# A decoder layer on one Trainium2 core: where the first cross tile gets its rows, and in which order the last setup work is done

## The chip, the cores and the metric

The kernel runs on one core of a Trainium2 chip. The metric is the device time of one execution in microseconds (us), lower is better, given as a median over runs. TensorE (PE) multiplies, VectorE (DVE) and GpSimd (POOL) do elementwise work and reductions, ScalarE (ACT) applies functions and copies out of PSUM, and SyncE (SP) issues DMAs. Each engine works through its own queue in order; semaphores tie the queues together.

## The reference

```python
x = x + attn(layernorm(x), w_qkv, w_out)            # 16 heads of 16, causal, over 32 positions
x = x + xattn(layernorm(x), ctx, seg, W_kvc, W_dq, W_uq, W_qr, W_uk, W_kr, W_uv, W_o)
x = x + ffn(layernorm(x), weight, bias)             # ternary weights, rows quantised to 8 bits
```

x is 32 x 64 x 256 in float32. Self-attention runs over the first axis (32 positions) for each of 64 columns. Cross-attention runs over the 64 rows of each of the 32 batches, with 16 heads: queries q_c = x W_dq (96 wide), a part per head without rotation and a part with rotary embedding (64 wide); keys and values from kv_c = ctx W_kvc (64 wide). A key counts for a row only if its index is at most the row's id and at least the id less 8. The feed-forward layer is one 256 x 256 product.

## The kernel before, in words

The 2048 rows are handled in 16 tiles of 128 rows, twice. Phase A is self-attention: a tile is 4 columns with their 32 positions, and the tiles' results x1 (128 x 256, two buffers by parity) are stored to x1_dram in HBM. Phase B is cross-attention and feed-forward: a tile is two batches with their 64 rows, so tile 0 of phase B needs rows out of all 16 tiles of phase A. Both phases are software pipelines over a step number i from -2 to 19 (sweep, L77); in a step several tiles are at work, each in another stage. p is the parity of the step.

The order of work on every engine is written out by hand in step_a and step_b of each engine's block.

SyncE: step_a loads tiles of x and weights and stores x1 (store_x1, L365). After phase A it waits until all 16 stores have landed (L395) and then reads the tiles of phase B into xall (load_b, L398), tile 0 and tile 1 in step -2. In phase B it also issues swap_halves (four DMAs that exchange halves of the rotary part of the queries), spread_keys and spread_rows (copies of keys and key rows to the other partitions), and the stores of the result.

At the end of phase A come two kinds of setup for phase B. The first is eleven products of weights (product, L852, and product_out, L627): 0 to 2 are the ternary weights, the gamma row and the rotary key weights, 3 to 6 fold W_uq with W_uk into wq_latent, 7 to 10 fold W_uv with W_o into wvo, for head groups 1, 0, 3, 2. The operand W_o lies in wo, which is the space of qq (queries of phase B, two parities): groups 0 and 1 in parity 0's half, groups 2 and 3 in parity 1's. So products 7 and 8 have to be done before queries of tile 0 are written, and products 9 and 10 before those of tile 1. The second is keys: for four groups of four tiles, keys(g) on TensorE (L892, two passes of 512 columns in float32), keys_out(g) on ScalarE (L613, one copy and two of 32 partitions), rope_keys(g) on VectorE for g = 0 (L1229), on GpSimd for the rest (L491); then key_rows(g) (L902, four transposes) and key_rows_out(g) (L620, two copies).

For a tile t of phase B the order is: statistics (L1174, bn_stats and bn_aggr), inverse_root on GpSimd (L450), standardise (L1182, xh), transpose_x (L774), x_t on ScalarE (L551), q_c (L950) and its copy (L660), queries (L956): kind 0 is the rotary part in two groups of four heads, copied by rope_queries on VectorE (L1287) and finished by add_rope (L1297) after swap_halves; kind 1 is the latent part in two groups, copied by queries_latent_out on ScalarE (L681). Kind 1 of a group uses the PSUM bank of kind 0's group, and kind 0 of the next tile waits until that is copied. Then scores_b (L970, 128 small matmuls), mask_b and row_max on VectorE, submax on GpSimd (L290), exps on ScalarE (L563), sums and reciprocals on VectorE, normalise on GpSimd (L297), turn_p (L992), weigh_b (L1005), contexts (L665), project_b (L1035), and the feed-forward part.

Step -2 of TensorE transposes tile 0, step -1 makes its queries, step 0 makes its scores and the queries of tile 1, step 1 turns and weighs tile 0's probabilities and makes the scores of tile 1. The setup work that remains is set between: on TensorE keys(0) to keys(3) and key_rows(0) stand in phase A's last step (L938 to L941), product 7 in step -2, key_rows(1), product 8 and product 9 in step -1, product 10 and key_rows(2) in step 0, key_rows(3) in step 1. ScalarE's copies stand correspondingly, in step_b (L728), and keys_out(3) at the end of step -2. VectorE has visible() and rope_keys(0) (L1268, L1269) between the phases, ahead of the statistics of tile 0. In step 0 its order is rope_queries(1, 0), standardise(2), rope_queries(1, 1), mask_b(0), row_max(0), statistics(3), add_rope(1), sums(0), reciprocals(0). GpSimd has rope_keys(2) ahead of submax(0) in step 0.

Of the kernel before, what the change touches and what calls it, by code (L numbers as in the profile page):

```python
# [7 lines left out]
P = 128  # L8
E = 256
# [66 lines left out]

def sweep(step):  # L77


    for i in range(-2, NT + 4):  # L80
        step(i, i % 2)


def decoder_layer(nc, x, ctx_t, seg, w_qkv_t, w_out_t, w_kvc, w_kvc_t, w_dq, w_uq_t, w_qr,
                  w_uk_t, w_kr, w_uv_t, w_o, w_ff, b_ff, ident_c, causal_c, parity_c,
                  cos_c, sin_c, sin_q_c, kidx_c, x1_dram, out):
    with ExitStack() as ctx:
# [44 lines left out]
        wo = qq[:, :, :, :, :].rearrange("p a c h t -> p (a c h t)").rearrange("p (h e) -> p h e", h=H)  # L132
# [68 lines left out]
        hr = sb("hr", [P, 2, E])  # L201
        hc = sb("hc", [P, 2, E])
        xq = sb("xq", [P, 2, E], BF16)
        xqt = sb("xqt", [P, 2, KT, P], BF16)
        ffs = sb("ffs", [P, 2, E])
        res = sb("res", [P, 2, E])
# [12 lines left out]
        x1_out = [sem(f"x1_out{p}") for p in range(2)]  # L219
        x1_in = [sem(f"x1_in{p}") for p in range(2)]  # L220
# [86 lines left out]
        product_kinds = [("ternary", 0), ("gamma", 0), ("keys", 0)] + [("queries", g) for g in range(4)] + [("values", g) for g in (1, 0, 3, 2)]  # L307

        product_turns = {(NT - 1, 0): range(0, 3), (NT - 1, 1): (3, 4), (NT, 1): (5, 6)}
        block = ctx.enter_context(nc.Block())  # L310

        @block.sync
        def _(eng):
# [24 lines left out]
            wo_heads, wo_parts = w_o.rearrange("p (g h) e -> g p h e", g=4), wo.rearrange("p (g h) e -> p g h e", g=4)  # L338

            def load_weights(i):  # L340
# [21 lines left out]
                if 11 <= i < 15:  # L362
                    eng.dma_start(wo_parts[:, i - 11, :, :], wo_heads[i - 11]).then_inc(in_wo, 16)
# [53 lines left out]
            def step_b(i, p):  # L417
                if i == -2:
                    load_b(0, p)
# [123 lines left out]
        def _(eng):  # L543
# [44 lines left out]
            def step_a(i, p):  # L588
# [138 lines left out]

            def step_b(i, p):  # L728
                if i >= NT - 1:
                    step_end(i, p)  # L730
                    return
                if i == -1:
                    key_rows_out(1)
                    product_out(8)
# [9 lines left out]
                if i == -2:  # L744
                    key_rows_out(0)
                if i == 0:
                    product_out(10)
# [10 lines left out]
                if i == -2:  # L758
                    product_out(7)
                    keys_out(3)  # L760
                if i == -1:
                    product_out(9)
                if i == 0:
                    key_rows_out(2)
# [8 lines left out]
        def _(eng):  # L773
# [78 lines left out]
            def product(n, heads_of=range(4)):  # L852
# [29 lines left out]
                else:  # L882
                    if n == 7:
                        eng.wait_ge(in_wo, 16 * 4)
                    for h in heads_of:
                        c = 64 * (h % 2 ^ h // 2)
                        final = eng.matmul(dst[c:c + KVC, (h // 2) * E:(h // 2 + 1) * E], wuv_t[:, 4 * g + h, :], wo[:, 4 * g + h, :],
                                          start=True, stop=True)
# [27 lines left out]
            def step_a(i, p):  # L916
# [170 lines left out]

            def step_b(i, p):
                if i >= NT - 1:
# [3 lines left out]
                first = i == 0  # L1093
                if live(i + 1):
                    queries(i + 1, 1 - p, 0, (0, 1))
                if live(i) and not first:
                    scores_b(i, p)
                if i == -1:
                    key_rows(1)
                    product(8)  # L1100
                if first:
                    scores_b(i, p)
                if i == 1:
                    key_rows(3)
                if live(i - 1):
                    turn_p(i - 1, 1 - p, 0)
                    turn_p(i - 1, 1 - p, 1)
                if live(i + 2):
                    transpose_x(i + 2, p, b_xh, c_x2, i - 1, b_t, b_xt_ps)
                if i == -2:  # L1110
                    product(7, range(2))
                if first:
                    product(10)
                if live(i + 1):
                    queries(i + 1, 1 - p, 1, (0,))
                if live(i - 1):
                    weigh_b(i - 1, 1 - p)
# [5 lines left out]
                if i == -2:  # L1123
                    product(7, range(2, 4))
                if i == -1:
                    product(9)
                if first:
                    key_rows(2)


                if live(i - 1):
                    project_b(i - 1, 1 - p, range(HP // 2))
                if live(i - 2):
                    turn_quantised(i - 2, p)
                if live(i - 1):
                    project_b(i - 1, 1 - p, range(HP // 2, HP))
# [7 lines left out]
        def _(eng):  # L1144
# [228 lines left out]
            def step_b(i, p):  # L1373
# [4 lines left out]
                if i == -2:  # L1378
                    statistics(0, p, xall[:, 0, :], x1_in[p], nth(0, p), stat, mv, b_stat, b_mean, b_xh)
# [7 lines left out]
                if live(i + 2) and i != -1:  # L1387
# [7 lines left out]
                if live(i):  # L1395
                    mask_b(i, p)
                    row_max(i, p, N, b_masked, b_max)
                if live(i + 3):
                    statistics(i + 3, 1 - p, xall[:, i + 3, :], x1_in[1 - p], nth(i + 3, 1 - p), stat, mv, b_stat, b_mean, b_xh)
# [65 lines left out]
```

## Time and profile before

| | us |
|---|---|
| median of 3 runs | 347.32 |
| lowest, highest | 346.38, 348.71 |
| the profiled execution | 347.17 |
| its span, first to last instruction | 345.3 |
| PE busy | 317.9 (92%) |
| DVE busy | 279.8 (81%) |
| ACT busy | 171.7 (50%) |
| POOL busy | 174.9 (51%) |

The span is what the profile's times count from; 1.9 us of the execution lie around it. Busy times are sums over the whole span; phase A takes about its first third, the cross steps from about 154 us on are alike, and the last 15 us run out with one tile after another. The rows further down are from the stretch between.

### The profile page before, as it was taken

How to read it: one execution, taken by the hardware profiler on the slowest of the kernel's cores; microseconds unless marked ns; L12 is line 12 of the kernel's file. 1: busy time of each engine (PE TensorE's matmuls, PEld its weight loads, DVE VectorE, ACT ScalarE, POOL GpSimd, SP SyncE). 2: the span in 40 equal slices, each digit the busy share in tenths (PEclk: the TensorE clock that was granted, in tenths of full speed). 3: DMA queues.
4: the chain of work that ended last, by engine and by line, in shares of the span. 5: the costliest groups of instructions: out<-in, count | busy, mean ns of one | idle time of the engine just before them, and what ended most of it. 6: DMA issues, size and time to landing. Idle time of an engine off the chain costs nothing.

```text
span 345.3 us, 13316 instructions
## 1 busy us (share of the span) xinstructions
PE 317.9 (92%) x5476; PEld 266.6 (77%) x5476; DVE 279.8 (81%) x581; ACT 171.7 (50%) x391; POOL 174.9 (51%) x224
## 2 busy tenths in 40 slices
PE   8989799998999989899999999999999999999671
PEld 8777587776877468788888888898998898887450
DVE  1499778786866447889989999999999999997954
ACT  1666456564654763446246337436535634733441
POOL 1354354444434064786555565655746656464532
PEclk9999999999999999999999999999999999999995
DMA  4540643534431234444223213123303311320000
GB/s 133 138 106 4 159 133 113 160 118 143 123 93 37 62 84 107 102 93 101 50 71 93 46 50 94 42 55 95 93 6 89 93 35 47 79 63 18 16 18 30
DMA packets 21804, 27.55 MB, mean 80 GB/s; under 512 B 7472, under 2 KB 17264, under 8 KB 21744
## 3 DMA queue, kind: packets, MB, share of 16 engines
q1 hardware_dynamic: 21312, 26.61, 29.4%
q8 instruction: 44, 0.72, 0.8%
q10 hardware_dynamic: 432, 0.09, 0.1%
q14 instruction: 16, 0.13, 0.1%
HBM read 12.53 MB, written 4.19 MB: 48 GB/s over the span
## 4 chain that ended last, share of the span: by engine, by line
PE 62%; DVE 15%; issue 8%; DMA 6%; POOL 4%; ACT 3%; SPq 0%; DVEq 0%; POOLq 0%; ACTq 0%
PE bank L966 15%; PE bank L1044 15%; PE quad L987 8%; DMA xall<-x 5%; PE quad L1017 4%; PE quad L1001 4%; PE bank L786 3%; PE bank L953 3%; DVE xh L1185 2%; PE bank L849 2%; POOL sd L294 2%; DVE rs L1202 2%; PE quad L822 2%; PE bank L778 2%; PE quad L838 1%
## 5 line engine op out<-in xcount | busy, mean ns | idle before, releaser
L301 POOL TENSOR_TENSOR pn<-pe,ri 128x512 f32<-128x512 f32 (+1 forms) x32 | 46.4, 1451 | 51.6 <-DVE ri L1206 51.6
L294 POOL TENSOR_TENSOR sd<-sm,mx 128x512 f32<-128x512 f32 (+1 forms) x32 | 46.5, 1452 | 38.3 <-DVE mx L1198 38.1
L1044 PE MATMUL bank<-wvo,kx 128*128 128x256 f32 x256 | 61.3, 387 | 1.9 <-ACT kx L668 1.6
L1044 PEld LDWEIGHTS bank<-wvo,kx 128*128 128x128 f32 x256 | 46.3, 190 | 8.1 <-ACT kx L668 2.3
L689 ACT ACTIVATE hsq<-late 128x256 f32<-128x256 f32 x16 | 6.7, 417 | 65.3 <-DVE late L1185 65.3
L585 ACT ACTIVATE kx<-bank,parity 128x256 f32<-128x256 f32 x64 | 25.1, 476 | 26.1 <-PE bank L786 26.1
L987 PE MATMUL quad<-kall,qq 64*64 64x64 f32 x2048 | 34.1, 220 | 1.3 <-issue 1.2
L987 PEld LDWEIGHTS quad<-kall,qq 64*64 64x64 f32 x2048 | 31.7, 135 | 3.6 <-issue 1.9
L966 PE MATMUL bank<-qct,wq_latent 96*128 96x128 f32 x256 | 34.0, 276 | 0.0
L786 PE MATMUL bank<-xt,wqkv 128*128 128x128 f32 x256 | 32.8, 281 | 0.5 <-ACT xt L554 0.5
L1202 DVE TENSOR_REDUCE rs<-pe 128x16 f32<-128x512 f32 (+2 forms) x33 | 30.2, 914 | 3.6 <-ACT pe L566 3.4
L786 PEld LDWEIGHTS bank<-xt,wqkv 128*128 128x128 f32 x256 | 29.8, 191 | 3.8 <-issue 2.2
L453 POOL TENSOR_TENSOR ve<-mv,ln_eps 128x1 f32<-128x1 f32 x48 | 11.6, 242 | 40.4 <-DVE mv L1180 40.4
L966 PEld LDWEIGHTS bank<-qct,wq_latent 96*128 96x128 f32 x256 | 31.1, 192 | 0.8 <-issue 0.8
L1198 DVE TENSOR_REDUCE mx<-sm 128x16 f32<-128x512 f32 (+2 forms) x33 | 30.7, 929 | 1.1
L966 PE MATMUL bank<-qct,wq_rope 96*128 96x128 f32 x256 | 31.5, 276 | 0.0
L966 PEld LDWEIGHTS bank<-qct,wq_rope 96*128 96x128 f32 x256 | 29.9, 192 | 1.0 <-ACT qct L663 0.4
L566 ACT ACTIVATE pe<-sd 128x512 f32<-128x512 f32 (+1 forms) x33 | 27.4, 829 | 6.3 <-POOL sd L294 6.3
L455 POOL TENSOR_TENSOR rstd<-ve,neg_half 128x1 f32<-128x1 f32 x48 | 27.1, 564 | 3.8
L1294 DVE TENSOR_TENSOR q_sin<-bank,sin_q 128x512 f32<-128x512 f32 x32 | 22.0, 686 | 3.0 <-PE bank L966 3.0
L1300 DVE TENSOR_TENSOR qq<-qq,q_sw 128x1024 f32<-128x1024 f32 x16 | 20.6, 1286 | 4.5 <-DMA q_sw<-q_sin 4.5
L658 ACT ACTIVATE pt<-quad 128x512 f32<-128x512 f32 x32 | 17.4, 594 | 11.7 <-PE quad L1001 11.6
(125 smaller groups left out, 614.2 us busy)
## 6 DMA issues: line engine op xcount, KB each, us to landing
q_sw<-q_sin SPq DMA_DIRECT2D x64, 128.0 KB, 2.3
xall<-x SPq DMA_DIRECT2D x16, 128.0 KB
x_dram<-x SPq DMA_DIRECT2D x16, 128.0 KB
qq<-w_o SPq DMA_DIRECT2D x4, 512.0 KB, 5.5
xall<-x_dram SPq DMA_DIRECT2D x16, 128.0 KB, 2.4
out<-res SPq DMA_DIRECT2D x16, 128.0 KB, 2.1
kall<-kall SPq DMA_DIRECT2D x8, 128.0 KB, 2.3
wqkv<-w_qkv_t SPq DMA_DIRECT2D x3, 256.0 KB, 5.2
```

Source lines behind the costliest of these rows:

```text
L294: eng.tensor_tensor(heads_in(sd, p, width, half), heads_in(sm, p, width, half), mx[:, p, some, None].to_broadcast([P, some.stop - some.sta ...
L301: eng.tensor_tensor(heads_in(pn, p, width, half), heads_in(pe, p, width, half), ri[:, p, some, None].to_broadcast([P, some.stop - some.sta ...
L455: eng.tensor_tensor(rt[:, p, :], vet[:, p, :], neg_half[:, :], ALU.pow).then_inc(done, 1)
L566: eng.activation(heads_in(pe, p, width, half), heads_in(sd, p, width, half), ACT.Exp, scale=scale).then_inc(done, 1)
L585: final = eng.activation(kx[:, p, :, j, :], a_kp, ACT.Copy, scale=parity[:, 2 + j:3 + j])
L786: final = eng.matmul(dst[:, f, :], wqkv[:, k, (f0 + f) * P:(f0 + f + 1) * P], xt[:, p, k, :], start=k == 0, stop=k == KT - 1)
L966: final = eng.matmul(bank[g][:, h * P:(h + 1) * P], w[:, 4 * g + h, :], qct[:, p, :], start=True, stop=True)
L987: final = eng.matmul(quad[64 * b:64 * b + 64, 2 + s, N * h:N * h + N], qq[rows[s], p, part, h, 64 * b:64 * b + 64], kall[rows[s], s ^ part ...
L1044: final = eng.matmul(b_y, ctxo[:, p, h, :], wvo[:, h, :], start=h == 0, stop=h == HP - 1)
L1198: eng.tensor_reduce(mx[:, p, half_heads(half)], heads_in(sm, p, width, half), AX.X, ALU.max).then_inc(done, 1)
L1202: eng.tensor_reduce(rs[:, p, half_heads(half)], heads_in(pe, p, width, half), AX.X, ALU.add).then_inc(done, 1)
L1294: eng.tensor_tensor(dst.rearrange("p h (b q) -> p (h b) q", b=BPT), src, table[:, None, :].to_broadcast([P, HP, N]), ALU.mult).then_inc(do ...
```

## The change

Rows of the first cross tile: tile 0 of xall is no longer read back after all stores. In step NT of phase A, SyncE waits for the stores of tiles 0 to 13 and reads the 60 rows of each of the two batches that these hold; the last 4 rows of each batch, which tiles 14 and 15 hold, are taken from x1 in SBUF by four small DMAs (take_rows), three of them issued by SyncE and one by ScalarE (tile 15, batch 1), ahead of its squared_window. All six count on a semaphore first_in, on which the statistics of tile 0 wait. The stores stay.

Order: keys(3), key_rows(0) and key_rows(1), products 9 and 10 and their copies move to later places in steps -1 and 0, on TensorE and ScalarE; SyncE's spread_rows(0) moves to step 0; on VectorE standardise(2) moves behind row_max(0).

Place: half of W_o (groups 2 and 3) is loaded into a tensor tail, whose space belonged to hr, hc, ffs and res. Products 9 and 10 take groups 2 and 3 in this order.

```diff
+def loaded(t, p):
+    return nth(t, p) - 16 * (p == 0)
...
-        wo = qq[:, :, :, :, :].rearrange("p a c h t -> p (a c h t)").rearrange("p (h e) -> p h e", h=H)
+        tail = sb("tail", [P, 4, 2, E])
+        hr, hc, ffs, res = (tail[:, i, :, :] for i in range(4))
+        wo_in = [qq[:, 0, :, :, :].rearrange("p c h t -> p (c h t)").rearrange("p (g h e) -> p g h e", g=2, h=4),
+                 tail[:, :, :, :].rearrange("p i a e -> p (i a e)").rearrange("p (g h e) -> p g h e", g=2, h=4)]
...
-        product_kinds = ... + [("values", g) for g in (1, 0, 3, 2)]
+        product_kinds = ... + [("values", g) for g in (1, 0, 2, 3)]
+        def take_rows(eng, t, p, b):
+            eng.wait_ge(a_x1, t + 1)
+            eng.dma_start(xall[N * b + NPT * t:N * b + NPT * t + NPT, 0, :], x1[b:P:L, p, :]).then_inc(first_in, 16)
...
@@ sync, step_a
                 load_weights(i)
+                if i == NT:
+                    for q in range(2):
+                        eng.wait_ge(x1_out[q], 16 * (NT // 2 - 1))
+                    for b in range(BPT):
+                        eng.dma_start(xall[N * b:N * b + N - 2 * NPT, 0, :], x1_dram[b, 0:N - 2 * NPT, :]).then_inc(first_in, 16)
                 for t, parity_t in self_finished(i, p):
+                    if last(t):
+                        take_rows(eng, t, parity_t, 0)
                     store_x1(t, parity_t)
+                if i == NT:
+                    for b in range(BPT):
+                        take_rows(eng, NT - 2, 0, b)
@@ sync, step_b
-                if i == -2:
-                    load_b(0, p)
...
                 if i == -1:
-                    spread_rows(0)
                     spread_keys(1)
                 if i == 0:
+                    spread_rows(0)
                     spread_rows(1)
@@ scalar, step_a
                 if i == NT + 1:
+                    take_rows(eng, NT - 1, 1, 1)
                     squared_window()
@@ scalar
+            def step_begin(i, p):
+                if i == -2:
+                    x_t(0, p, b_xt_ps, b_qc_ps, b_xt, b_t)
+                    q_c(0, p)
+                    product_out(7)
+                if i == -1:
+                    keys_out(3)
+                    product_out(8)
+                    x_t(1, p, b_xt_ps, b_qc_ps, b_xt, b_t)
+                    queries_latent_out(0, 1 - p, 0)
+                    q_c(1, p)
+                    queries_latent_out(0, 1 - p, 1)
+                if i == 0:
+                    key_rows_out(0)
+                    product_out(9)
+                    key_rows_out(1)
+                    queries_latent_out(1, 1 - p, 0)
+                    product_out(10)
+                    x_t(2, p, b_xt_ps, b_qc_ps, b_xt, b_t)
+                    queries_latent_out(1, 1 - p, 1)
+                    q_c(2, p)
+                    key_rows_out(2)
+                    exps(0, p, N, CROSS_SCALE, b_diff, b_norm, b_exp)
@@ tensor, step_a
                 if i == NT + 1:
-                    for g in range(NG):
+                    for g in range(NG - 1):
                         keys(g)
-                    key_rows(0)
@@ tensor
+            def step_begin(i, p):
+                if i == -2:
+                    transpose_x(0, p, b_xh, c_x2, 0, b_t, b_xt_ps)
+                    product(7, range(2))
+                    q_c(0, p)
+                    product(7, range(2, 4))
+                if i == -1:
+                    queries(0, 1 - p, 0, (0, 1))
+                    keys(3)
+                    product(8)
+                    transpose_x(1, p, b_xh, c_x2, 0, b_t, b_xt_ps)
+                    queries(0, 1 - p, 1, (0,))
+                    q_c(1, p)
+                    queries(0, 1 - p, 1, (1,))
+                if i == 0:
+                    queries(1, 1 - p, 0, (0, 1))
+                    scores_b(0, p)
+                    key_rows(0)
+                    product(9)
+                    key_rows(1)
+                    queries(1, 1 - p, 1, (0,))
+                    product(10)
+                    transpose_x(2, p, b_xh, c_x2, 0, b_t, b_xt_ps)
+                    queries(1, 1 - p, 1, (1,))
+                    q_c(2, p)
+                    key_rows(2)
@@ vector, step_b
                 if i == -2:
-                    statistics(0, p, xall[:, 0, :], x1_in[p], nth(0, p), ...)
+                    statistics(0, p, xall[:, 0, :], first_in, 16 * 3 * BPT, ...)
...
-                if live(i + 2) and i != -1:
+                if live(i + 2) and i not in (-1, 0):
                     standardise(i + 2, ...)
...
                     row_max(i, p, N, b_masked, b_max)
+                if i == 0:
+                    standardise(i + 2, ...)
```

On TensorE and ScalarE, step_b calls step_begin for steps -2 to 0; from step 1 on both orders are as before.

## Rows read from the trace of the kernel before

**Rows 1.** Engines by stretch, one full cross step: start:end, length, busy (x instructions), clock.

```profile
154.00:166.40 12.40, 12.40 (x212) 10.96 (x210) 11.40 (x25) 6.07 (x13) 6.66 (x9) 1.00 0.38 86
```

**Rows 2.** Chain of waits at the self-to-cross boundary: start us, us, what.

```profile
117.16 1.94 DMA xall<-x_dram
```

**Rows 3.** Timeline, DVE, boundary and steps 0, 1: start us, us, operation.

```profile
113.41 0.42 DVE L1217 TENSOR_TENSOR x<-bank,xall 128x256 f32<-128x256 f32 x1 [1.30 <-PE bank L849]
...
118.29 0.69 DVE L1237 TENSOR_TENSOR kall<-kall,k_swap 64x512 f32<-64x512 f32 x1
119.12 0.43 DVE L1177 BATCH_NORM_STATS2 stat<-xall 128x6 f32<-128x256 f32 x1
...
133.61 1.47 DVE L1185 TENSOR_SCALAR xh<-xall,mv,rstd 128x256 f32<-128x256 f32 x1
...
136.20 1.21 DVE L1276 TENSOR_TENSOR sm<-quad,window 128x1024 f32<-128x1024 f32 x1
...
150.33 2.15 DVE L1300 TENSOR_TENSOR qq<-qq,q_sw 128x1024 f32<-128x1024 f32 x1 [0.68 <-DMA q_sw<-q_sin]
```

**Rows 4.** Timeline, PE, from the last key group to weigh_b(0).

```profile
118.36 1.88 PE L899 MATMUL quad<-pn,wk 128*128 128x512 f32 x4
...
121.43 0.41 PE L778 MATMUL bank<-ident,xh 128*128 128x128 f32 x2 [0.80 <-DVE xh L1185]
...
125.92 1.08 PE L887 MATMUL quad<-qq,st 128*64 128x256 f32 x8
127.60 0.44 PE L778 MATMUL bank<-ident,xh 128*128 128x128 f32 x2 [0.60 <-DVE xh L1185]
...
128.77 0.60 PE L953 MATMUL bank<-xt,wdq 128*96 128x128 f32 x4
...
131.21 2.05 PE L966 MATMUL bank<-qct,wq_rope 96*128 96x128 f32 x16
133.19 2.10 PE L987 MATMUL quad<-kall,qq 64*64 64x64 f32 x128
...
139.02 0.46 PE L909 MATMUL bank<-ident,kall 64*128 64x64 f32 x4
...
147.99 1.09 PE L1017 MATMUL quad<-pt,kvn 64*64 64x256 f32 x16 [0.48 <-DVE sm L1276]
```

**Rows 5.** Timeline, ACT, boundary to step 0.

```profile
112.77 1.04 ACT L645 ACTIVATE window<-window 128x1024 f32<-128x1024 f32 x1
115.13 0.60 ACT L615 ACTIVATE kall<-quad 128x512 f32<-128x512 f32 x1 [1.31 <-PE quad L899]
...
124.76 1.19 ACT L617 ACTIVATE pt<-quad 32x512 f32<-32x512 f32 x2
...
128.07 0.38 ACT L554 ACTIVATE xt<-bank 128x256 f32<-128x256 f32 x1 [0.42 <-PE bank L778]
...
131.33 0.60 ACT L641 ACTIVATE wvo<-quad 128x512 f32<-128x512 f32 x1 [0.43 <-PE quad L887]
...
137.79 0.60 ACT L684 ACTIVATE qq<-bank 128x512 f32<-128x512 f32 x1 [0.47 <-PE bank L966]
...
139.62 0.76 ACT L624 ACTIVATE kvn<-bank 64x256 f32<-64x256 f32 x2
140.68 1.06 ACT L566 ACTIVATE pe<-sd 128x1024 f32<-128x1024 f32 x1 [0.30 <-POOL sd L294]
```

**Rows 6.** Timeline, the DMA issues on ACT's queue at the start.

```profile
1.62 0.65 ACTq L546 DMA_DIRECT2D causal<-causal_c  x1
```

**Rows 7.** Timeline, POOL, step 0.

```profile
133.65 1.28 POOL L499 TENSOR_TENSOR pt<-pt,sin_t 64x512 f32<-64x512 f32 x1
...
138.74 1.90 POOL L294 TENSOR_TENSOR sd<-sm,mx 128x1024 f32<-128x1024 f32 x1 [2.46 <-DVE mx L1198]
```

**Rows 8.** Timeline, PE, the last wait of the kernel.

```profile
340.67 0.37 PE L1055 MATMUL bank<-ident_b,xq 128*128 128x128 bf16 x2 [4.97 <-DVE xq L1329]
```

**Rows 9.** Engines and clock in a stretch of that wait.

```profile
337.50:338.00 0.50, 0.00 (x0) 0.00 (x0) 0.10 (x1) 0.15 (x1) 0.20 (x1) 0.64 0.00 0
```

More of the change, by code:

```diff
@@ L302, in normalise @@
                               ri[:, p, some, None].to_broadcast([P, some.stop - some.start, width]), ALU.mult).then_inc(done, 1)
-        product_kinds = [("ternary", 0), ("gamma", 0), ("keys", 0)] + [("queries", g) for g in range(4)] + [("values", g) for g in (1, 0, 3, 2)]
+        product_kinds = [("ternary", 0), ("gamma", 0), ("keys", 0)] + [("queries", g) for g in range(4)] + [("values", g) for g in (1, 0, 2, 3)]
         product_turns = {(NT - 1, 0): range(0, 3), (NT - 1, 1): (3, 4), (NT, 1): (5, 6)}
+        def take_rows(eng, t, p, b):
+            eng.wait_ge(a_x1, t + 1)
+            eng.dma_start(xall[N * b + NPT * t:N * b + NPT * t + NPT, 0, :], x1[b:P:L, p, :]).then_inc(first_in, 16)
         block = ctx.enter_context(nc.Block())
@@ L757, in step_b @@
                     queries_latent_out(i + 1, 1 - p, 1)
[L758 to L764, printed above, removed]
                 if live(i):
@@ L1091, in step_b @@
                     return
-                first = i == 0
                 if live(i + 1):
                     queries(i + 1, 1 - p, 0, (0, 1))
[L1096 to L1102, printed above, removed]
+                scores_b(i, p)
                 if i == 1:
                     key_rows(3)
-                if live(i - 1):
-                    turn_p(i - 1, 1 - p, 0)
-                    turn_p(i - 1, 1 - p, 1)
+                turn_p(i - 1, 1 - p, 0)
+                turn_p(i - 1, 1 - p, 1)
                 if live(i + 2):
                     transpose_x(i + 2, p, b_xh, c_x2, i - 1, b_t, b_xt_ps)
[L1110 to L1113, printed above, removed]
                 if live(i + 1):
                     queries(i + 1, 1 - p, 1, (0,))
-                if live(i - 1):
-                    weigh_b(i - 1, 1 - p)
+                weigh_b(i - 1, 1 - p)
                 if live(i + 2):
@@ L1121, in step_b @@
                     queries(i + 1, 1 - p, 1, (1,))
[L1123 to L1132, printed above, removed]
+                project_b(i - 1, 1 - p, range(HP // 2))
                 if live(i - 2):
                     turn_quantised(i - 2, p)
-                if live(i - 1):
-                    project_b(i - 1, 1 - p, range(HP // 2, HP))
+                project_b(i - 1, 1 - p, range(HP // 2, HP))
                 if live(i - 2):
@@ L1378, in step_b @@
                 if i == -2:
-                    statistics(0, p, xall[:, 0, :], x1_in[p], nth(0, p), stat, mv, b_stat, b_mean, b_xh)
+                    statistics(0, p, xall[:, 0, :], first_in, 16 * 3 * BPT, stat, mv, b_stat, b_mean, b_xh)
                 if live(i - 2):
@@ L1397, in step_b @@
                     row_max(i, p, N, b_masked, b_max)
+                if i == 0:
+                    standardise(i + 2, p, xall[:, i + 2, :], mv, rstd, xh, b_rstd, b_xt_ps, i + 1, b_xh)
                 if live(i + 3):
-                    statistics(i + 3, 1 - p, xall[:, i + 3, :], x1_in[1 - p], nth(i + 3, 1 - p), stat, mv, b_stat, b_mean, b_xh)
+                    statistics(i + 3, 1 - p, xall[:, i + 3, :], x1_in[1 - p], loaded(i + 3, 1 - p), stat, mv, b_stat, b_mean, b_xh)
                 if live(i - 2):
```

24 lines of the change are left out of this document (10 added, 14 removed).

## The prediction

> **What bounds the kernel now.** I read the table of engines by stretch first, then the chain of waits around the place where self-attention ends and cross-attention begins, then the timelines of the four engines there. In a full cross step TensorE is busy 12.40 of 12.40 us and VectorE 11.40 [rows 1]: from step 2 on the kernel is a TensorE queue with no room in it, so whatever makes that queue start later or earlier comes out at the end one for one, and the same work done ahead of it costs nothing if it fills idle time. So one instant has to be found: when weigh_b(0) in step 1 can start. In the kernel before that is 147.99, and it waited 0.48 us, last for VectorE's masked scores of tile 1 (L1276) [rows 4]. All TensorE work that the change moves lies ahead of this point in both kernels; it has to be done by then, but its order decides the wait.
>
> The wait runs back so: mask of tile 1, the rotation and standardising in front of it on VectorE, sums and reciprocals of tile 0, exps(0) on ScalarE. exps(0) starts at 140.68, 0.30 us after ScalarE's last work, released by GpSimd's subtraction, which began at 138.74 and took 1.90 [rows 5, 7]. From exps(0) to weigh_b(0) are 147.99 - 140.68 = 7.31 us, a chain of softmax work that the change leaves as it is.
>
> **Part 1, the first tile's rows.** Before, tile 0 is read back in 1.94 us from 117.16, and lands at 119.10 [rows 2]; bn_stats of it starts at 119.12. But VectorE has only just finished rope_keys(0) there: its last operation ran from 118.29 for 0.69, to 118.98 [rows 3], and it stands ahead of the statistics in VectorE's queue, unchanged. So two microseconds of earlier data are worth at most 119.12 - 118.98 = 0.14 us. Against it stands the new issue on ScalarE: it waits for the last residual, at 113.41 + 0.42 = 113.83 [rows 3], and sits ahead of the squared window, which ran at 112.77 for 1.04, and so of keys_out(0), which started at 115.13 [rows 5]. An issue on ScalarE's queue took up to 0.65 us [rows 6]: 113.83 + 0.65 + 1.04 = 115.5, so keys_out(0), and through it rope_keys(0), come up to 0.4 us late. Net between -0.14 and +0.3; I take 0. SyncE gets five more issues and gives up one: four of them fall before 113.8, where it waits for residuals; take_rows of tile 15 delays the last store and tile 1's read by about 0.6 us, to some 120.4, still ahead of tile 1's statistics, which follow xh(0). Rows that pass from SBUF to SBUF I bound between the 1.94 of this read [rows 2] and twice that: landed by 118.3, before 118.98. Waiting for seven stores of each parity is over before tile 14's residual. Cost 0 for all of it; if the cover failed, each microsecond beyond 118.98 would be one microsecond.
>
> **Part 2, key group 3 and key_rows(0) leave the boundary.** Before, keys(3) ran from 118.36 for 1.88 and key_rows(0) for some 0.46 behind it [rows 4]. TensorE then still idled 0.80 us for xh(0), whose transpose started at 121.43 [rows 4]. So taking 2.3 us away in front of a wait makes the wait 2.9 us and gains nothing: step -1 starts at the same instant. Their place was free; they are now to be paid elsewhere.
>
> **Part 3, step -1.** rope(0), the rotary half of the queries, ends near 125.5 as before. Before, key_rows(1) and product(8) (1.08 at 125.92) followed and tile 1's transpose waited 0.60 us for xh, to 127.60 [rows 4]. Now keys(3) runs 125.5 to 127.4, product(8) to 128.3, the transpose (0.44) to 128.7: TensorE itself is 0.6 late. ScalarE is later still, because keys_out(3) stands before x_t(1): 0.60 + 1.19 us [rows 5] makes 129.2, product_out(8) 0.60 makes 129.8, x_t 0.38 makes 130.2, where it started at 128.07 before [rows 5]. q_c(1) (0.60, some 0.5 to the next start) ends at 130.7, the second latent group (2.05 for two, which with the next start at 133.19 is 0.99 each [rows 4]) at 131.7, its copy (0.60) at 132.3. rope(1) starts at 131.6 where it was 131.21 [rows 4], although product(9) is no longer ahead of it; scores_b(0) follows at 133.6 instead of 133.19. Before, the scores show no wait behind rope(1) [rows 4], so tile 0's rotated queries were there by 133.19, and nothing ahead of them moves. So this part costs 0.4 at the scores.
>
> **Part 4, step 0.** The mask of tile 0 began at 136.20 before [rows 3], late because standardise(2) stood ahead of it: 1.47 us for an operation over 256 columns (the residual over as many takes 0.42 [rows 3]), waiting behind GpSimd's rope_keys(2) (133.65 for 1.28 [rows 3, 7]). With standardise(2) behind the maximum, the mask starts when the scores end, 133.6 + 2.1 = 135.7, and GpSimd's subtraction at 138.74 - 0.5 = 138.2, ending 140.1. That is the gain of the change, 0.5 us. It is not used: exps(0) stands on ScalarE behind key_rows_out(2), the last of TensorE's step. From the end of the scores at 135.6: key_rows(0) 0.4, product(9) 1.0, key_rows(1) 0.4, latent group 1.0, product(10) 1.0, transpose 0.4, latent group 1.0, q_c 0.5, key_rows(2) 0.4, sum 6.1 us [rows 4] with an overlap of 0.1 taken off each, so 141.7, and the copy of the key rows 0.76 [rows 5] makes 142.45. exps(0) starts there, against 140.68: +1.8 us. ScalarE's other copies between (0.60 each [rows 5]) fit between TensorE's steps. That before key_rows(2) started at 139.02 and its copy at 139.62 shows that this queue order was just hidden behind the subtraction; its cover is gone.
>
> From exps(0) on the old 7.31 us follow, 142.45 + 7.3 = 149.75 for weigh_b(0), if nothing else moves. VectorE's add_rope(1) sits ahead of sums(0), which now starts 1.8 us later, while its input comes no later. rope_keys(3) follows GpSimd's normalisation in both. TensorE ends rope(2) at 143.7 and the scores of tile 1 at 145.8; VectorE masks them at about 149.7 - 1.2 = 148.5 (1.21 for the mask [rows 3]).
>
> **Part 5, the weights' new place.** Same four loads of the same size; products 9 and 10 swap only which they read. 0 us. It is what makes the order of part 3 legal.
>
> **Sum.** 0 (rows) + 0 (idle grown) + 1.75 (exps(0) late) = +1.75 us. The profiled execution has 347.17 us (span 345.3 and 1.9 around it), 0.15 below the median of 347.32: 347.17 + 1.75 = 348.9. This term's own bounds: hand-overs that overlap a little better give +1.0, ones that add 0.1 us at each of nine steps +2.6; so 348.2 to 349.8.
>
> **Contention, weighed.** standardise(2) now starts as the maximum ends, 0.1 us before GpSimd's subtraction. The rows show both engines taking turns: besides the 1.47 above, add_rope at 150.33 took 2.15 [rows 3]. I take VectorE as first, since its queue needs no semaphore from another engine, and pay nothing. The Trainium skill, GPSIMD Engine Reference, section Specifications, says that GpSimd's SBUF interfaces are shared with VectorE and contended by its two-port modes and by operations with two SBUF inputs. By that rule the first to come decides, and the two rows agree with it.
>
> **The rivals.** (a) GpSimd wins that race: xh(2) waits for the subtraction, to 140.1 + 0.4 = 140.5, the transpose slips from 139.45 to 140.6, all behind it by 1.1: +2.9 us, 350.0. For it: the two rows of turns. Against: start order. (b) The other side: TensorE and ScalarE get through step 0's list quicker than the old step's spacing says, so that exps(0) is released by GpSimd at 140.2, and the gain of part 4 comes through: -0.5, with the 0.14 of part 1 -0.65: 346.5. It decides where the 6.9 us from the scores' end to exps(0) shrink to 4.6, or the scores start over 1.8 us earlier. Against: TensorE's own 6.1 us are its busy time. (c) The clock. The wait for xh(0) grows from 0.8 to 2.9 us. At the kernel's end TensorE waited 4.97 us before 340.67, from 335.70 on, and the granted clock had come to 0.64 in the mean of 337.50 to 338.00 [rows 8, 9], two microseconds into the wait: falling from 2.4 to 1.2 GHz. Ahead of that wait it had worked little, here it works without a break. If it fell, some 4 us of work from 121.4 could take up to twice as long; I take +2 on top: 350.9. The Trainium skill, TensorE: Matmul & The Clock Gate, section What's actually happening, says that an idle TensorE is throttled to the lower clock until it has been active again. By that rule the longer wait is a risk that the kernel before didn't run; no row here shows a fall within the kernel's body. (d) That the change doesn't do what it says, in part, is inside the forecast: early rows wait for VectorE.
>
> **How the numbers follow.** Forecast 0.62, (a) 0.12, (b) 0.18, (c) 0.08. The likeliest gives 348.9, its own range 347.8 to 350.0 with the spread of medians. Medians of this kernel spread from 346.38 to 348.71; with it (b) reaches to 346.0 and (a) to 350.8, so the range is 346.0 to 350.8, leaving out most of (c) and the tail of (b). About 1% is what a measurement of this kernel can tell from no change: 343.8 and 350.8 are its edges. Faster by over 1% needs (b) and more, 0.04; slower by over 1% is (c), part of (a), 0.10; within 0.86.
>
> **What would show it.** Right: first bn_stats in cross within 0.3 us of 119.12; TensorE idle near 2.9 us ahead of xh(0)'s transpose, clock 1.00; ScalarE's x_t(1) near 129.8; scores_b(0) near 133.6; mask(0) near 135.7; exps(0) near 142.4, released by TensorE's key rows and not by GpSimd; weigh_b(0) near 149.7; later steps still 12.4 us apart. Wrong: exps(0) released by the subtraction before 141; statistics(0) at 117; a clock under 1 around 121; a weigh_b(0) whose wait ends on another engine; steps that have slack and take the delay in.

## The result, and the profile after

| | before | after |
|---|---|---|
| median | 347.64 | 353.62 |
| lowest, highest | 346.38, 348.71 | 351.68, 356.19 |
| the profiled execution | 347.17 | 355.10 |
| its span | 345.3 | 353.2 |
| mean granted clock of the span | 0.989 | 0.972 |

The changed kernel is slower: ratio 1.0187, 95% interval 1.0146 to 1.0228. The forecast was +1.75 us; the medians say +6.0 and the two profiled executions +7.93. A ratio leaves out executions more than 1.5% above the fastest of their kernel (one in run 4, five in run 5, each time those with the lowest mean granted clocks, 0.972 and less), while the medians below are over all executions.

All marks of the boundary, here and in the experiments, are read from one profiled execution of each kernel and counted from the end of self-attention's last residual (the L1217 row of [rows 3], 113.83 before, 113.59 after), so that what happened earlier drops out.

| us from the last residual to the start of | before | after |
|---|---|---|
| keys_out(0), ScalarE | 1.30 | 2.38 |
| statistics of tile 0, VectorE | 5.29 | 6.24 |
| rope(0), TensorE | 9.72 | 12.34 |
| scores_b(0), TensorE | 19.36 | 25.26 |
| mask_b(0), VectorE | 22.37 | 27.49 |
| exps(0), ScalarE | 26.85 | 34.16 |
| weigh_b(0), TensorE | 34.16 | 41.47 |
| project_b(0), TensorE | 36.64 | 43.95 |

The boundary costs 43.95 - 36.64 = 7.31 us. The last residual itself came 0.24 earlier, and 0.86 is added in the last tiles: 7.31 - 0.24 + 0.86 = 7.93. From exps(0) to weigh_b(0) are 7.31 us before and 7.31 after: that part of the forecast held to the hundredth. (That this length equals the loss is chance.)

TensorE in the changed kernel, timeline, answering to [rows 4] (keys(2) is the first row, the transpose of tile 0 the second, then q_c, rope(0), keys(3), scores_b(0), key_rows(2), weigh_b(0)):

```profile
116.40 1.88 PE L933 MATMUL quad<-pe,wk 128*128 128x512 f32 x4
122.14 0.66 PE L812 MATMUL bank<-ident,xh 128*128 128x128 f32 x2 [3.85 <-DVE xh L1227]
...
123.78 1.17 PE L986 MATMUL bank<-xt,wdq 128*96 128x128 f32 x4
...
125.93 3.79 PE L999 MATMUL bank<-qct,wq_rope 96*128 96x128 f32 x16
129.51 3.21 PE L933 MATMUL quad<-pn,wk 128*128 128x512 f32 x4
...
138.85 2.10 PE L1020 MATMUL quad<-kall,qq 64*64 64x64 f32 x128
...
146.47 0.46 PE L943 MATMUL bank<-ident,kall 64*128 64x64 f32 x4
...
155.06 1.09 PE L1050 MATMUL quad<-pt,kvn 64*64 64x256 f32 x16 [0.47 <-DVE sm L1318]
```

The wait in front of xh(0)'s transpose is 3.85 us. Behind it rope(0) takes 3.79 us where the same sixteen records took 2.05 [rows 4], and keys(3) 3.21 where it took 1.88. Durations that nearly double without more work point at the clock. Engines and granted clock by stretch (start:end, length, busy of PE, PEld, DVE, ACT, POOL with instructions, clock, DMA share, GB/s) of the same execution:

```profile
120.00:121.00 1.00, 0.00 (x0) 0.00 (x0) 0.43 (x2) 0.98 (x3) 0.20 (x2) 1.00 0.00 0
121.00:122.00 1.00, 0.00 (x0) 0.00 (x0) 0.42 (x2) 0.39 (x1) 0.54 (x1) 0.97 0.45 139
122.00:123.00 1.00, 0.86 (x4) 0.56 (x6) 0.50 (x2) 0.17 (x1) 0.20 (x2) 0.50 0.89 231
...
126.00:128.00 2.00, 2.00 (x10) 2.00 (x10) 0.00 (x0) 0.60 (x1) 1.48 (x2) 0.50 0.04 8
...
131.00:132.00 1.00, 1.00 (x2) 0.34 (x1) 0.85 (x4) 0.00 (x0) 0.00 (x0) 0.50 0.32 74
132.00:133.00 1.00, 1.00 (x6) 0.28 (x6) 0.03 (x1) 0.24 (x1) 0.74 (x2) 0.91 0.88 201
...
330.00:334.00 4.00, 3.66 (x10) 2.98 (x11) 3.63 (x11) 1.21 (x3) 2.92 (x4) 0.57 0.01 2
```

The clock is 1.00 at 120 to 121, with TensorE idle since about 118.3, then 0.50: 1.2 GHz instead of 2.4, and back at 132 to 133. Some ten microseconds of the boundary ran at half clock. The last of these rows shows a second stretch near the end; project_b in it took 5.30 us where it takes 3.72 at full clock:

```profile
330.34 5.30 PE L1077 MATMUL bank<-wvo,kx 128*128 128x256 f32 x16 [1.59 <-ACT kx L689]
```

ScalarE, timeline, answering to [rows 5, 6] (ACTq is its DMA queue, SPq that of SyncE): the new issue on its queue, the squared window, keys_out(0), the last copies of keys_out(3), x_t(1), key_rows_out(2), exps(0):

```profile
113.63 1.33 ACTq L319 DMA_DIRECT2D xall<-x  x1
115.00 1.06 ACT L666 ACTIVATE window<-window 128x1024 f32<-128x1024 f32 x1 [2.38 <-issue]
115.97 0.58 ACT L636 ACTIVATE kall<-quad 128x512 f32<-128x512 f32 x1
...
133.37 1.19 ACT L638 ACTIVATE pt<-quad 32x512 f32<-32x512 f32 x2
...
135.07 0.38 ACT L574 ACTIVATE xt<-bank 128x256 f32<-128x256 f32 x1
...
146.96 0.77 ACT L645 ACTIVATE kvn<-bank 64x256 f32<-64x256 f32 x2
147.75 1.06 ACT L586 ACTIVATE pe<-sd 128x1024 f32<-128x1024 f32 x1
```

The issue took 1.33 us, twice the dearest issue on that queue before [rows 6], and the window starts right behind it. SyncE's issue of the other batch's four rows, of the same shape, took 0.50 at the same moment:

```profile
113.62 0.50 SPq L319 DMA_DIRECT2D xall<-x  x1
```

VectorE, answering to [rows 3] (the last operation of rope_keys(0), the statistics of tile 0, mask_b(0), standardise(2)), and GpSimd's subtraction, answering to [rows 7]:

```profile
119.11 0.69 DVE L1279 TENSOR_TENSOR kall<-kall,k_swap 64x512 f32<-64x512 f32 x1
119.83 0.43 DVE L1219 BATCH_NORM_STATS2 stat<-xall 128x6 f32<-128x256 f32 x1
...
141.08 1.22 DVE L1318 TENSOR_TENSOR sm<-quad,window 128x1024 f32<-128x1024 f32 x1 [0.59 <-PE quad L1020]
...
143.48 0.41 DVE L1227 TENSOR_SCALAR xh<-xall,mv,rstd 128x256 f32<-128x256 f32 x1
```

```profile
143.64 2.00 POOL L300 TENSOR_TENSOR sd<-sm,mx 128x1024 f32<-128x1024 f32 x1 [3.58 <-DVE mx L1240]
```

The statistics start on the heels of rope_keys(0), not of the rows, which had no part in any wait. standardise(2) went ahead of GpSimd's subtraction in 0.41 us, as forecast, so rival (a) did not come. The subtraction ended at 145.64, exps(0) started at 147.75, behind key_rows_out(2) and with no wait on GpSimd in its row.

### The profile page after: what moved, and what is told of

Read it like the earlier page. It is cut to its first block, busy times and chain, and to the rows that moved or that the text cites. A ratio compares the mean times of both kernels' runs of the same rounds, so it can differ in the third digit from the quotient of the medians.

```text
span 353.2 us, 13322 instructions
## 1 busy us (share of the span) xinstructions
PE 323.6 (92%) x5476; PEld 269.9 (76%) x5476; DVE 279.5 (79%) x581; ACT 171.4 (49%) x391; POOL 174.7 (49%) x224
## 4 chain that ended last, share of the span: by engine, by line
PE 66%; DVE 12%; issue 7%; DMA 5%; ACT 5%; POOL 3%; ACTq 0%; SPq 0%; DVEq 0%; POOLq 0%
PE bank L999 16%; PE bank L1077 16%; PE quad L1020 9%; DMA xall<-x 5%; PE quad L1050 4%; PE quad L1034 4%; PE bank L820 3%; PE bank L986 3%; PE bank L883 2%; DVE xh L1227 2%; PE quad L856 2%; PE bank L812 2%; DVE rs L1244 1%; PE quad L872 1%; POOL sd L300 1%
## 5 line engine op out<-in xcount | busy, mean ns | idle before, releaser
L1077 PE MATMUL bank<-wvo,kx 128*128 128x256 f32 x256 | 62.9, 394 | 1.9 <-ACT kx L689 1.6
L1077 PEld LDWEIGHTS bank<-wvo,kx 128*128 128x128 f32 x256 | 47.5, 195 | 8.5 <-ACT kx L689 2.3
L999 PE MATMUL bank<-qct,wq_rope 96*128 96x128 f32 x256 | 33.2, 285 | 0.0
L999 PEld LDWEIGHTS bank<-qct,wq_rope 96*128 96x128 f32 x256 | 31.6, 201 | 1.1 <-ACT qct L684 0.9
```

The source lines that it names most:

```text
L999: final = eng.matmul(bank[g][:, h * P:(h + 1) * P], w[:, 4 * g + h, :], qct[:, p, :], start=True, stop=True)
L1077: final = eng.matmul(b_y, ctxo[:, p, h, :], wvo[:, h, :], start=h == 0, stop=h == HP - 1)
```

## The experiments

**1. The wait filled.** Is it the clock?

```diff
                     for g in range(NG - 1):
                         keys(g)
+                    for n in range(12):
+                        eng.matmul(quad[:, 3, 0:P], ones[:, :], ones[:, :], start=True, stop=True)
```

> The changed kernel with twelve idle matmuls of ones (into a part of quad that is overwritten later) behind keys(2), so that TensorE works through most of its wait for xh(0). They add nothing to any result. Theory (the longer wait lets the clock fall to 1.2 GHz, and the work behind it pays some 4.5 us): granted clock 1.00 from 118 to 136 us, rope(0) 2.05 us instead of 3.79, keys(3) 1.88 instead of 3.21, weigh_b(0) near 150.6 instead of 155.06, time some 4.5 us below the changed kernel, near 349.5. Rival (the order of work and the issue on ScalarE are the cause, the clock a side effect in one profile): time within 1 us of the changed kernel.

Measured 350.50 us (349.16 to 352.92), ratio 1.0077 (1.0043 to 1.0111); project_b(0) at 39.25 instead of 43.95. TensorE, the filling matmuls, the transpose, rope(0), keys(3):

```profile
119.66 2.84 PE L976 MATMUL quad<-ones 128*128 128x128 f32 x24
123.67 0.41 PE L812 MATMUL bank<-ident,xh 128*128 128x128 f32 x2 [1.18 <-DVE xh L1229]
...
125.78 2.05 PE L1001 MATMUL bank<-qct,wq_rope 96*128 96x128 f32 x16
127.67 1.88 PE L933 MATMUL quad<-pn,wk 128*128 128x512 f32 x4
```

rope(0) is back at 2.05 and keys(3) at 1.88. The same kernel with 2.84 us of useless work in it reaches project_b(0) 4.70 us earlier. In this pair of executions the clock is the largest part of the loss.

**2. All rows issued by SyncE.**

```diff
                     if last(t):
                         take_rows(eng, t, parity_t, 0)
+                        take_rows(eng, t, parity_t, 1)
...
-                    take_rows(eng, NT - 1, 1, 1)
                     squared_window()
```

> The changed kernel with the last rows of batch 1 issued by SyncE too, behind those of batch 0, instead of by ScalarE ahead of its squared window. Theory (the issue takes 1.33 us of ScalarE's queue and comes out whole behind keys_out(0) and rope_keys(0)): statistics of tile 0 0.7 to 0.95 us earlier, near 118.9, TensorE's wait 0.7 shorter at 3.1 us, which may or may not let the clock fall; with the clock still falling the time is 0.7 to 1 us lower, near 352.7, without it near 348.5. Rival (ScalarE's delay is hidden): statistics near 119.8 still, same time.

Measured 352.50 (350.11 to 355.06), ratio 1.0112 (1.0076 to 1.0149). The statistics are at 5.18, 1.06 earlier than after the change and 0.11 earlier than before it. TensorE, the transpose of tile 0 and rope(0):

```profile
121.22 0.41 PE L812 MATMUL bank<-ident,xh 128*128 128x128 f32 x2 [2.79 <-DVE xh L1227]
...
124.55 2.36 PE L999 MATMUL bank<-qct,wq_rope 96*128 96x128 f32 x16
```

TensorE waited 2.79 us, and in the profiled execution the clock fell again, for a shorter stretch (0.50 from 122 to 125 us): project_b(0) at 39.73. A second microsecond of the loss is the issue on ScalarE, and the whole worth of the early rows is the 0.11.

**3. Both.** The edits of experiments 1 and 2 together.

> The changed kernel with both edits: the wait filled with twelve matmuls (nine tenths of it) and all rows issued by SyncE. What is left of the change is the order of the work. Theory: clock 1.00, statistics near 118.9, scores_b(0) 0.4 us and exps(0) 1.8 us later against the kernel before, time 1.5 to 2 us above the kernel before, near 349.2. Rival (the order itself costs nothing once the clock holds): within 0.5 us of the kernel before. Rival (the order costs more than counted): 3 us or more above.

Measured 349.26 (347.52 to 352.44), ratio 1.0039 (0.9999 to 1.0079); by the times alone what is left can't quite be told from zero. In the profile project_b(0) is at 38.19, exps(0) at 28.40 against 26.85: +1.55, which with the 0.11 of the early rows makes 1.66 us for the order of the work. scores_b(0) stood at 19.50, 0.14 late and not 0.4; the rest arose behind the scores.

**4. The rows alone, in the order of before.** The diff is the change's lines for rows on SyncE, ScalarE (take_rows ahead of squared_window) and VectorE, on the kernel before.

> The kernel before with the rows of the first tile alone changed (five issues by SyncE, one by ScalarE), its order of work and the place of the output weights untouched. Theory (the read back was never ahead of rope_keys(0), and the issue on ScalarE costs): statistics of tile 0 0.7 us later than before, TensorE waits for xh(0) about 1.5 us instead of 0.8, clock 1.00, time 0.7 us above the kernel before, near 348.2. Rival (early rows gain): statistics near 117, time 1 us or more below.

Measured 350.27 (348.41 to 354.25), ratio 1.0063 (1.0027 to 1.0100). The statistics came 0.95 us later, as the theory of the issue has it, but "clock 1.00" was wrong. TensorE, key_rows(0), the transpose of tile 0 and q_c, and the stretches:

```profile
120.66 0.46 PE L930 MATMUL bank<-ident,kall 64*128 64x64 f32 x4
122.86 0.41 PE L799 MATMUL bank<-ident,xh 128*128 128x128 f32 x2 [1.75 <-DVE xh L1206]
...
124.13 1.17 PE L974 MATMUL bank<-xt,wdq 128*96 128x128 f32 x4
```

```profile
118.00:122.00 4.00, 3.11 (x11) 1.26 (x9) 2.59 (x5) 3.90 (x7) 0.47 (x2) 1.00 0.13 34
122.00:126.00 4.00, 3.14 (x14) 1.52 (x14) 0.93 (x3) 1.41 (x5) 2.57 (x5) 0.67 0.40 98
126.00:130.00 4.00, 3.96 (x30) 2.89 (x28) 2.30 (x4) 3.02 (x6) 2.22 (x2) 0.90 0.01 4
```

The wait was 1.75 us here, and the clock fell all the same: project_b(0) at 39.10, 2.46 late, of which 0.95 is the issue and the remaining 1.51 I put down to the clock. So the early rows alone, as the change takes them, already lose.

**5 and 6. The wait alone.** The kernel before with a longer wait for xh(0) and nothing else, without and with filling (the two last lines of the diff are in the second kernel only; dst stands for a flat view of the tile).

```diff
                     statistics(0, p, xall[:, 0, :], x1_in[p], nth(0, p), stat, mv, b_stat, b_mean, b_xh)
+                    for dst in (hr, ffs, res, hc, hsq):
+                        eng.tensor_tensor(dst, window[:, 0:NT // 2, :], window[:, NT // 2:NT, :], ALU.add)
...
                     key_rows(0)
+                    for n in range(10):
+                        eng.matmul(bank[3][:, 3 * P:4 * P], ones[:, :], ones[:, :], start=True, stop=True)
```

> The kernel before with five additions on VectorE between the statistics and the standardising of tile 0; they write five spaces that are not read until they are written again, and change no result. TensorE's wait for xh(0), 0.8 us before, becomes about 2.8 us, as long as in the changed kernel without its issue on ScalarE; the order of the work is that of before. Theory (the wait itself lets the clock fall): weigh_b(0), counted from the last residual of self-attention, 2.0 us later for the wait and 1.5 to 4.5 us later for work at 1.2 GHz; time 3.5 to 6.5 us above the kernel before. Rival (only the delay counts, the clock falls because of something else in the change): 2.0 us above.

> The same, with ten matmuls of ones behind key_rows(0), into columns of a bank that are overwritten later, so that TensorE works through all but half a microsecond of the longer wait. Theory: the clock holds at 2.4 GHz and what is left is the delay alone, 2.0 us above the kernel before. Rival (filling does nothing): the same time as without it.

Without filling 352.91 (347.93 to 356.40), with it 350.50 (348.88 to 352.47). The ten executions without filling had mean clocks from 0.991 down to 0.959, those with it from 0.991 to 0.982. In the unfilled kernel's profiled execution the clock happened to hold, with a wait of 2.72 us (key_rows(0), transpose, rope(0)):

```profile
119.12 0.46 PE L909 MATMUL bank<-ident,kall 64*128 64x64 f32 x4
122.31 0.41 PE L778 MATMUL bank<-ident,xh 128*128 128x128 f32 x2 [2.72 <-DVE xh L1185]
...
124.42 2.05 PE L966 MATMUL bank<-qct,wq_rope 96*128 96x128 f32 x16
```

There project_b(0) is at 38.58, 1.94 late: the delay and nothing else. So the wait does not make the clock fall each time. What the runs without filling show is how widely they scatter: in five of the ten the mean clock is 0.972 or less, while none of the 35 executions of the kernel before is under 0.979 and none with filling under 0.982; their median is 2.4 us above that with filling, the dearest 5.9. That the longer wait makes the fall possible and filling takes the risk away is argued from these clocks and not shown: no trace says where in the five the clock fell, and the ratios, which leave these five out, are 1.0060 (1.0019 to 1.0101) without filling and 1.0086 (1.0055 to 1.0117) with it, so by them filling gains nothing here. That the filled median stands 2.95 above the kernel before, where project_b(0) shows 2.21, was not followed up.

**7. exps(0) ahead of the last copies**, on the kernel of experiment 3.

```diff
                     x_t(2, p, b_xt_ps, b_qc_ps, b_xt, b_t)
+                    exps(0, p, N, CROSS_SCALE, b_diff, b_norm, b_exp)
                     queries_latent_out(1, 1 - p, 1)
                     q_c(2, p)
                     key_rows_out(2)
-                    exps(0, p, N, CROSS_SCALE, b_diff, b_norm, b_exp)
```

> The changed kernel with TensorE's wait filled and all rows issued by SyncE (as in the run with both), and exps(0) on ScalarE moved up from behind key_rows_out(2) to directly behind x_t(2). Theory (the order costs because exps(0) stands behind the filled queue): counted from the last residual of self-attention, exps(0) starts at 26.3 us instead of 28.4, and weigh_b(0) at 33.6 instead of 35.7; time 2 us below the run with both and about 0.5 below the kernel before. Rival (the later scores and the later queries of tile 2 bind as well): less than 1 us gained on the run with both.

Measured 348.45 (346.61 to 349.45), ratio 1.0020 (0.9992 to 1.0049). exps(0) is at 26.33, as expected, but weigh_b(0) at 34.62 and not 33.6: of 2.07 us at exps(0), 1.09 arrive at weigh_b(0). The cause of the lateness was named rightly, and a second bound lay 1 us behind it. TensorE, rope(2) and weigh_b(0):

```profile
142.82 2.05 PE L1001 MATMUL bank<-qct,wq_rope 96*128 96x128 f32 x16 [0.50 <-ACT qct L684]
...
149.35 1.09 PE L1052 MATMUL quad<-pt,kvn 64*64 64x256 f32 x16
```

weigh_b(0) no longer waits for VectorE's masked scores, and from rope(2) to project_b(0) the chain of waits holds nothing but TensorE: what binds then is the amount of work on TensorE, to which the change added keys(3) in step -1 and key_rows(0) in step 0.

**8. The statistics ahead of rope_keys(0)**, on the kernel of experiment 7, with four filling matmuls instead of twelve.

```diff
             visible()
+            statistics(0, 0, xall[:, 0, :], first_in, 16 * 3 * BPT, stat, mv, b_stat, b_mean, b_xh)
             rope_keys(0)
```

> The last kernel with the statistics of tile 0 moved ahead of rope_keys(0) on VectorE, and four filling matmuls instead of twelve since the wait is shorter. Theory (the early rows were of no use because VectorE was busy with rope_keys(0)): counted from the last residual, statistics near 3.1 us instead of 5.2, the transpose of tile 0 near 6 instead of 7.5, rope(0) 1.2 us earlier, time about 1.2 us below the kernel with exps(0) moved and some 1.7 below the kernel before. Rival (the rows land later than 5 us, or ScalarE's keys_out(2) holds the copy of tile 0 back): same time as without the move.

Measured 346.88 (345.34 to 350.12), ratio 0.9999 (0.9962 to 1.0035). The statistics start at 2.21, even earlier than thought, rope(0) at 8.39 instead of 9.60, project_b(0) at 35.90 instead of 37.11: 1.21 us come through whole. This is what the early rows are worth once VectorE can take them; read back, they would land only at 119.10 - 113.83 = 5.27 [rows 2, 3]. Against the kernel before the time is the same within the interval.

**9. keys(3) back into the wait**, on the kernel of experiment 8 without filling.

```diff
-                    for g in range(NG - 1):
+                    for g in range(NG):
                         keys(g)
...
                 if i == -1:
                     queries(0, 1 - p, 0, (0, 1))
-                    keys(3)
                     product(8)
```

> The changed kernel with all rows issued by SyncE, exps(0) directly behind x_t(2), the statistics of tile 0 ahead of rope_keys(0), no filling matmuls, and keys(3) on TensorE back at the end of self-attention (its copy stays in step -1, key_rows(0) in step 0). Theory (keys(3) is free work in the wait, and fills it): rope(0) at 8.4 us from the last residual as in the run with the statistics moved, clock 1.00 there, scores_b(0) near 17 instead of 18.3, the first project_b near 34.6 against 36.64 in the kernel before, time about 2 us below the kernel before, near 345.7. Rival (keys(3) delays the transpose of tile 0, or the rotated queries bind instead): first project_b at 35.9 or later, no gain on the run with the statistics moved.

Measured 345.84 (343.96 to 347.03), ratio 0.9946 (0.9919 to 0.9974): 1.7 us below the kernel before by medians and faster than both kernels. VectorE (statistics, rope_keys(0)'s last operation, xh(0)) and TensorE (keys(3), transpose of tile 0, rope(0), transpose of tile 1, scores_b(0)):

```profile
114.96 0.43 DVE L1218 BATCH_NORM_STATS2 stat<-xall 128x6 f32<-128x256 f32 x1 [1.50 <-DMA xall<-x]
...
117.23 0.69 DVE L1278 TENSOR_TENSOR kall<-kall,k_swap 64x512 f32<-64x512 f32 x1
117.96 0.41 DVE L1226 TENSOR_SCALAR xh<-xall,mv,rstd 128x256 f32<-128x256 f32 x1
```

```profile
117.28 1.88 PE L933 MATMUL quad<-pn,wk 128*128 128x512 f32 x4
118.99 0.38 PE L812 MATMUL bank<-ident,xh 128*128 128x128 f32 x2
...
121.14 2.05 PE L999 MATMUL bank<-qct,wq_rope 96*128 96x128 f32 x16
...
125.19 0.44 PE L812 MATMUL bank<-ident,xh 128*128 128x128 f32 x2 [0.99 <-DVE xh L1226]
...
129.86 2.10 PE L1020 MATMUL quad<-kall,qq 64*64 64x64 f32 x128 [0.16 <-issue]
```

keys(3) runs into the transpose with no wait between, rope(0) starts at 8.39 in spite of it, the scores at 17.11 and project_b(0) at 34.70, against 34.6 expected.

**10. The order alone**, rows read back as before.

> The changed kernel with the rows of tile 0 read back from HBM as before: the order of the work and the place of the output weights alone. Theory: statistics at 5.3 us from the last residual as before, TensorE waits 2.9 us for xh(0), the clock falls for a part of what follows (1.5 us as in the run with rows by SyncE, up to 4.7), exps(0) stands 1.7 us later through the order; first project_b 3 to 6 us later than before, time 3 to 6 us above the kernel before. Rival (the issue on ScalarE is what makes the wait long enough): clock 1.00 and 1.7 us above.

Measured 351.32 (348.63 to 353.38), ratio 1.0098 (1.0065 to 1.0132). TensorE, transpose of tile 0, rope(0), keys(3):

```profile
121.07 0.41 PE L802 MATMUL bank<-ident,xh 128*128 128x128 f32 x2 [3.04 <-DVE xh L1217]
...
123.75 3.78 PE L989 MATMUL bank<-qct,wq_rope 96*128 96x128 f32 x16
127.33 2.84 PE L923 MATMUL quad<-pn,wk 128*128 128x512 f32 x4
```

The clock falls here too, with no issue on ScalarE in the kernel: taking keys(3) and key_rows(0) out of the boundary is enough. project_b(0) is at 41.66; less the order's 1.66 and 0.14 for later statistics, 3.22 us are the clock's.

## Why the prediction was wrong

The steps, each with what it measured at project_b(0):

| part | forecast | measured | from |
|---|---|---|---|
| early rows, tile 0 | -0.14 at most | -0.11 | run 2 or 3 against before |
| the issue on ScalarE | 0 to +0.3, taken with the row above as 0 | +1.06 | run 1 less run 3 |
| idle from keys(3) and key_rows(0), and the clock in it | 0, clock a rival | +4.70 | after less run 1 |
| order of steps -1 and 0 | +1.75 | +1.66 | run 3, less the early rows |
| sum | +1.75 | +7.31 | |

The measured column adds up by its making, since each row is a difference of neighbouring kernels, and each is from one profiled execution of a kernel. The row that depends on it most is the clock's: 4.70 us with the issue on ScalarE in the kernel, 39.73 - 38.19 = 1.54 without it (run 2 less run 3), 3.22 in run 10. The medians come near the issue and the order, and put the clock lower: 353.62 - 350.50 = 3.12 for the clock, 350.50 - 349.26 = 1.24 for the issue, 349.26 - 347.65 = 1.61 for the rest, 347.65 being the kernel before as measured beside runs 1 to 4. The weights' new place has no run of its own: it is in the changed kernel and in runs 1 to 3, so its cost, if any, is in the row of the order.

**The step that failed** is part 2, "taking 2.3 us away in front of a wait makes the wait 2.9 us and gains nothing", together with the chance of 0.08 and the price of 2 us given to rival (c). TensorE's start did not move, as it says; but the wait was not neutral. Rival (c) is what happened, with its own sign, a clock under 1 around 121: 0.97 from 121 to 122 and 0.50 behind it. The evidence used against it, that TensorE works without a break ahead of the wait, was an argument and not a row, and runs 4 and 10 refute it: with TensorE busy through every microsecond for over four microseconds ahead of them, waits of 1.75 and 3.04 us were followed by half clock. Over all the profiled executions the clock fell at the boundary in four of the five with a wait of 1.75 us or more (the changed kernel and runs 2, 4 and 10, not run 5), and in none of the seven whose wait was 1.18 us at most, short of itself or filled. The one row for the size, "the granted clock had come to 0.64" two microseconds into the last wait [rows 8, 9], pointed the right way and was set aside. The price of 2 us was too low as well, against 4.70 in the profiled execution and 3.12 by medians: half clock did not last for "some 4 us of work" but for about ten microseconds, and what it stretches is TensorE's busy time in them. The Trainium skill, TensorE: Matmul & The Clock Gate, section What's actually happening, describes the two clocks and the return to the lower one after idling. By that rule the change was a risk from the outset, and the trace agrees: 0.50 from 122 to 132 us.

**A term mis-sized** is the issue on ScalarE in part 1: "an issue on ScalarE's queue took up to 0.65 us", and 1.33 was measured. With 1.33 in it the prediction's own sum gives 113.83 + 1.33 + 1.04 = 116.2 for keys_out(0), 1.07 late, and 2.38 - 1.30 = 1.08 was measured. The bound was taken from DMAs of another shape, issued at the start, where nothing followed that mattered. The issue also lengthens TensorE's wait, to 3.85 us. The rest of part 1 held: rope_keys(0) and not the read gated tile 0, and the rows were in time. The Trainium skill, DMA: Bandwidth & Descriptors, section Issuing engines are not separate DMA queues, says that issuing from several engines saves only the sequencer's time to start a DMA. By that rule there was about one issue of SyncE, 0.50 us, to save, and it cost 1.33 on a queue with work behind it.

**Right** were parts 3 to 5 in kind and in sum. Within part 3 the scores were forecast 0.4 late and were 0.14 late with the clock held; within part 4 exps(0) was forecast 1.8 late and was 1.55, released by the copy of the key rows, as written. That rival (b), the gain of an earlier mask, needs exps(0) moved is shown by run 7; that it would then be worth 0.5 us was wrong by run 7's second bound. In run 8 TensorE still waited half a microsecond for ScalarE's x_t(1) behind keys_out(3), as part 3 had it:

```profile
129.67 0.68 PE L988 MATMUL bank<-xt,wdq 128*96 128x128 f32 x4 [0.51 <-ACT xt L575]
```

That VectorE would be first in the race of rival (a) was right; the reading of the rows behind it was less sure than it says. Of the two rows that are to agree with "the first to come decides", the standardising starts 0.04 us ahead of GpSimd's operation [rows 3, 7] and was the one slowed all the same.

In the last tiles the profiled execution lost another 0.86 us to a second fall of the clock. Falls also occur in stretches that no edit touched (mean clock 0.83 from 30 to 50 us in the profiled execution of run 3); this study did not look for their cause, and it takes them to make the spread of the kernel before (345.9 to 350.3 over 35 executions), which is argued and not shown.

## What to carry to other kernels

Idle time of TensorE in front of a wait is not free to lengthen: work that stands there cost nothing here (run 9), and with it the clock stayed up, so read the granted clock on both sides of every wait that a change makes longer, and price a fall by the busy time that follows. An early operand is worth what the queue ahead of its first reader leaves: here 0.11 us until the reader was moved, 1.21 after. A DMA is issued from the queue in which nothing urgent follows.

## What was not expected of the hardware

A wait of TensorE of only 1.75 us, behind continuous work, was followed by half clock (run 4), while one of 2.72 us in another kernel was not (run 5); the same kernel of run 5 ran between 347.93 and 356.40 us with mean clocks between 0.991 and 0.959. The same kernel can pay or not pay from one execution to the next, and one profile does not show the risk. The same small copy from SBUF to SBUF took 0.50 us to issue on SyncE and 1.33 on ScalarE. Adding 2.84 us of useless matmuls made the changed kernel 3.1 us faster by its median.
